# Issuing the probability-times-value matmuls of an attention kernel for two slots at a time

## The chip, the cores and the metric

One core of a Trainium2 chip runs the whole program. The metric is the device time of one execution in microseconds (us), lower is better; the kernel before has a median of 3506.85 us over three executions.

## What is computed

The reference is a residual block of two parts. Inputs are x of shape (4, 1024, 128), in float32.

```python
x = x + attn(layernorm(x))        # 16 heads of 8 channels, each row of the softmax over 1024 keys
x = x + cells(layernorm(x))       # six nodes in a chain
# each node c of the second part, from earlier nodes:
q = ew[c, 0] * (nodes[in_q] @ We[eq] + be[eq])
k = ew[c, 1] * (nodes[in_k] @ We[ek] + be[ek])
v = ew[c, 2] * (nodes[in_v] @ We[ev] + be[ev])
o = mha(q, k, v, Wq[c], Wk[c], Wv[c], Wo[c])      # 8 heads of 16 channels
nodes[c] = act_w[c] * o + q
```

Every attention is softmax(QK) times V over 1024 tokens. In the shapes run, the batch has 4 entries.

## The kernel before

**Steps and slots.** The work is cut into 32 steps (`STEPS`): 8 for the first attention (4 batch entries, 8 of its 16 heads at a time) and 24 for the six nodes (6 times 4 batch entries). A step is one attention of 8 heads over 1024 queries and 1024 keys. It is software-pipelined over iterations g: iteration g projects k and q of step g+2, finds the row maxima and projects v of step g+1, computes scores, exponentials and probability times value of step g, and normalises and projects the output of step g-1. Most iterations come out of two hardware loops whose body is two iterations (`LOOPS`, line 168).

An iteration has 32 slots n. A slot stands for 4 heads, 512 queries and 128 keys. The order of TensorE's instructions is written out by hand in its `body` (from line 770). For each half of a slot it issues

- the chores of that half (`chores`, line 96: the projections k, q1, q, v, out at slots 2, 4, 6, 11, 15, between the halves; `mrow`, which turns the maxima into rows, at slots 1 and 20, ahead of the first half),
- two score matmuls (`score`, L744): keys times queries, bf16, 128x512, into one of the three PSUM banks of `sc`,
- one pair of maxima matmuls (`max_scores`, L753): queries times all 1024 keys, bf16, for one of the 64 (head, block of queries) of the next step, into one of the two regions of the PSUM tile `ring`, in turn with the chores.

After both halves come the probability-times-value matmuls of an earlier slot (`pv`, L766): four heads, each a 128x32 weight block of `v_sb` against 128x512 of `probs`, in float32, into 32 partitions each of the one PSUM bank `acc`, which sums up over 8 slots. The table is

```python
def pv_slots(g, n):
    t = n - 2
    return [t] if (has_b(g) if t >= 0 else has_out(g)) else []
```

so slot n issues the `pv` of slot n-2.

**Who waits for whom.** ScalarE takes the exponential of each score bank (L842, four a slot) into `probs`, a ring of four slots. `score` i waits until exponential i-3 is done, since it takes that one's bank. ScalarE's exponential of slot n waits until the `pv` of slot n-4 is done. When 8 slots are summed, ScalarE copies `acc` to `ctx_t` (L861, `contexts`), between the first and the second exponential of slots 10, 18 and 26, and of slot 2 of the next iteration (`AT_DEN`); the first `pv` of the next 8 slots waits for that copy (`acc_free`). VectorE reduces every filled maxima region (L1141, two a slot) and evacuates the projections (L981, L975, L1128). A matmul that claims a `ring` region waits until the region filled two uses earlier is evacuated (`claim`, semaphores `ring_free0` and `ring_free1`).

Of the kernel before, what the change touches and what calls it, by code (L numbers as in the profile page):

```python
# [42 lines left out]
STEPS = ATTN_STEPS + NODES * B  # L43
SLOTS = 32
PRING = 4

AT_MROW1, AT_K, AT_Q1, AT_Q, AT_V, AT_OUT, AT_T1, AT_MROW0, AT_T2 = 1, 2, 4, 6, 11, 15, 17, 20, 29
AT_DEN, AT_RDEN = 2, 8  # L50


def has_b(g):
    return 0 <= g < STEPS
# [10 lines left out]
def has_out(g):  # L65
    return 0 <= g - 1 < STEPS


def tail(g):

    s = g - 1
    if 0 <= s < ATTN_STEPS:
        return "mid" if s % 2 else ""
    return "last" if STEPS - B <= s < STEPS else ""
# [11 lines left out]
def first_chores(g, n):  # L86

    return [use for use in chores(g, n) if use[0] == "mrow"]


def mid_chores(g, n):

    return [use for use in chores(g, n) if use[0] != "mrow"]
# [24 lines left out]

def pv_slots(g, n):

    t = n - 2
    return [t] if (has_b(g) if t >= 0 else has_out(g)) else []


G0 = -2
# [3 lines left out]
def per_iteration(g):  # L129
    b, m, a, o, t = has_b(g), has_max(g), has_proj(g), has_out(g), tail(g)  # L130
    return {
        "scores": 4 * SLOTS * b,
        "pv": sum(len(pv_slots(g, n)) for n in range(SLOTS)),
        "acc": 3 * b + o,
        "ring": len(ring_uses(g)),
        "proj": 1 * a,
        "mrow": b + m,
        "out": 1 * o,
        "tail": 1 * bool(t),
        "mid": 1 * (t == "mid"),  # L140
        "last": 1 * (t == "last"),
        "loads": 16 * (3 * (has_proj(g) and g > G0) + 2 * has_max(g) + 2 * has_out(g)),
    }
# [10 lines left out]
def value(name, g, pair=None, add=0, times=1):  # L154

    v = times * TOTAL[g][name] + add
    if pair is None:
        return v
    return v + times * (TOTAL[g + 2][name] - TOTAL[g][name]) * pair
# [11 lines left out]
def iterations(eng, body, first=G0, last=STEPS):  # L171

    g = first
    while g <= last:
        loop = next((l for l in LOOPS if l[0] == g), None)
        if loop:
            with eng.Fori(0, loop[1]) as pair:
                body(g, pair)
                body(g + 1, pair)
            g += 2 * loop[1]  # L180
        else:
            body(g, None)
            g += 1
# [13 lines left out]
def preln_attention_cell(nc, x, Wq, bq, Wk, bk, Wv, bv, Wo, bo, ew, act_w, We, be, fWq, fWk, fWv, fWo, ln_g, ln_b, out):  # L197
# [23 lines left out]
    with ExitStack() as ctx:  # L221
        def sb(name, shape, dt=F32):
            return ctx.enter_context(nc.sbuf_tensor(name, shape, dt))
# [8 lines left out]
        q_aug = sb("q_aug", [128, 2, HEADS, S], BF16)  # L232
        probs = sb("probs", [128, PRING, GROUP, 512])
        v_sb = sb("v_sb", [128, 2, NB, HEADS, 32])
# [100 lines left out]
        def filled(eng, g, pair, use):  # L335

            at, r = ring_use(g, use)
            eng.wait_ge(s["ring_full"], value("ring", g, pair, at + 1))
            return ring[:, r], ring_free[r]
# [39 lines left out]
        def flat(region):  # L379
            return region.rearrange("p a b -> p (a b)")  # L380
# [265 lines left out]
        def _(pe):  # L646
# [110 lines left out]
            def pv(g, pair, t):  # L757
# [7 lines left out]
                for j in range(GROUP):  # L765
                    last = pe.matmul(acc[32 * j:32 * j + 32, :], v_sb[:, par, kc, GROUP * hg + j, :],  # L766
                                     probs[:, t_in % PRING, j, :], start=kc == 0, stop=kc == 7)
                last.then_inc(s["pv_done"], 1)

            def body(g, pair):  # L770
                for n in range(SLOTS):
                    if has_max(g) and n % 16 == 0:
                        pe.wait_ge(aug_loaded[n // 16], aug_value(g, pair))
                    if has_b(g) and n % 16 == 0:
                        pe.wait_ge(mrow_loaded[n // 16], mrow_value(g, pair))
                    for half in range(2):
                        for use in (first_chores, mid_chores)[half](g, n):
                            chore(g, pair, use)
                        if has_b(g):
                            score(g, pair, n, 2 * half)  # L780
                            score(g, pair, n, 2 * half + 1)
                        if has_max(g):
                            max_scores(g, pair, 2 * n + half)
                    for t in pv_slots(g, n):
                        pv(g, pair, t)
# [28 lines left out]
        @block.scalar  # L814
        def _(act):
            def deviation(b):
                act.wait_ge(s["var_ready"], b + 1)
                act.activation(sd[:, :], var[:, :], ACT.Sqrt).then_inc(s["sd_done"], 1)

            def chore(g, pair, use):  # L820
                if use[0] == "t2":
                    region, free = filled(act, g, pair, use)
                    act.activation(rest_t[:, :], flat(region), ACT.Copy).then_inc(free, 1)
                elif use[0] == "mrow":
                    region, free = filled(act, g, pair, use)
                    act.activation(mrow_sb[0:96 + 3 * GROUP, use[1], :], region[0:96 + 3 * GROUP, 0, 0:S // 4],  # L826
                                   ACT.Copy).then_inc(free, 1)

            def body(g, pair):
                for n in range(SLOTS):  # L830
                    for use in first_chores(g, n):
                        chore(g, pair, use)
                    if has_b(g):

                        if n >= PRING or has_out(g):
                            act.wait_ge(s["pv_done"], value("pv", g, pair, n - PRING + 1 + 2 * has_out(g)))
                        for j in range(GROUP):
                            if j == 1:
                                contexts(g, pair, n)
                            i = 4 * n + j  # L840
                            act.wait_ge(s["scores_ready"], value("scores", g, pair, i + 1))
                            act.activation(probs[:, n % PRING, j, :], sc[:, i % 3, :], ACT.Exp).then_inc(s["exp_done"], 1)  # L842
                    else:
                        contexts(g, pair, n)
                    for use in mid_chores(g, n):
                        chore(g, pair, use)
                    if tail(g) and n == AT_T1 + 6:
                        act.wait_ge(s["var_ready"], value("tail", g, pair, B + 1))
                        act.activation(sd[:, :], var[:, :], ACT.Sqrt).then_inc(s["sd_done"], 1)  # L849

            def contexts(g, pair, n):
                if n == AT_DEN and has_out(g):
                    context(g, pair, (g - 1) % 2, 3, 2)
                if n in (10, 18, 26) and has_b(g):
                    q = n // 8 - 1
                    context(g, pair, g % 2, q, 8 * (q + 1) + 2 * has_out(g))

            def context(g, pair, par, q, pvs):

                act.wait_ge(s["pv_done"], value("pv", g, pair, pvs))  # L860
                act.activation(ctx_t[:, par, q // 2, 512 * (q % 2):512 * (q % 2) + 512], acc[:, :],  # L861
                               ACT.Copy).then_inc(s["acc_free"], 1)

            deviation(0)
            body(G0, None)
            for b in range(1, B):
                deviation(b)
            act.wait_ge(s["prep_evac"], len(JOBS))
            act.wait_ge(s["prep_stored"], 16 * N_STORED)
            act.wait_ge(s["prep_x_stored"], 16 * (N_STORED1 + 6))  # L870
            iterations(act, body, G0 + 1)
# [294 lines left out]
```

## Time and profile before

| what | value |
|---|---|
| median of 3 executions | 3506.85 us |
| lowest, highest | 3502.83, 3507.28 us |
| profiled execution, first to last instruction (its span) | 3508.8 us |
| TensorE busy | 95% |
| VectorE, ScalarE, GpSimd busy | 78%, 64%, 22% |
| mean granted TensorE clock | 0.965 of full |

For the profiled execution the profile gives its span and no separate device time; the span is 1.95 us above the median. PE is TensorE's matmuls, PEld its weight loads, DVE VectorE, ACT ScalarE, POOL GpSimd, SP the engine that issues the DMAs. "Busy" of PE is overlapped: matmuls are pipelined, so the recorded durations of neighbours overlap, and the distance from one start to the next is what an instruction costs there.

### The profile page before, as it was taken

The page shows a single profiled execution, that of the slowest core. Times are in us where ns is not written, and L with a number is a line of the kernel's source. Part 1 is how long each engine was busy: PE and PEld are TensorE (multiplying, and loading weights), DVE is VectorE, ACT ScalarE, POOL GpSimd, SP SyncE. Part 2 cuts the span into 40 slices and gives each one's busy share as a digit, 9 for nine tenths or more (in the row PEclk, how much of TensorE's full clock was granted, in tenths as well). Part 3 has the DMA queues.
Part 4 walks back from the last instruction along what each step waited for, and adds up shares of the span by engine and source line. Part 5 has one row for each costly group of instructions (what it writes and reads, how often), then busy time and mean ns, then how long its engine had stood idle before and what let it go on. Part 6 is the DMA issues. An engine that isn't in the chain of part 4 may idle for free.

```text
span 3508.8 us, 59852 instructions
## 1 busy us (share of the span) xinstructions
PE 3331.0 (95%) x18157; PEld 1048.5 (30%) x18157; DVE 2749.8 (78%) x2714; ACT 2245.2 (64%) x4321; POOL 760.0 (22%) x618
## 2 busy tenths in 40 slices
PE   4899999999999999999999999999999999999984
PEld 3123323233233333333333333323333332333221
DVE  7888878878788887878788788878878787888842
ACT  0066666666666766666676666767666676766674
POOL 1212202122112122211212222121222212222110
PEclk7599999999999999999999999999999999999997
DMA  8523334343244444344444433444344344434201
GB/s 194 108 72 75 81 77 102 79 114 69 82 85 103 93 96 75 90 83 82 103 93 93 76 92 80 89 96 99 88 101 77 71 103 82 102 87 73 52 28 32
DMA packets 172234, 304.94 MB, mean 87 GB/s; under 512 B 36762, under 2 KB 67118, under 8 KB 171694
## 3 DMA queue, kind: packets, MB, share of 16 engines
q1 hardware_dynamic: 171886, 300.59, 39.6%
q8 instruction: 183, 3.00, 0.4%
q14 instruction: 165, 1.35, 0.2%
HBM read 203.99 MB, written 96.49 MB: 86 GB/s over the span
## 4 chain that ended last, share of the span: by engine, by line
PE 90%; DVE 5%; issue 3%; ACT 1%; DMA 1%; SPq 0%; ACTq 0%; DVEq 0%
PE acc L766 29%; PE sc L744 28%; PE ring L753 25%; PE ring L690 5%; DVE mx L1141 3%; PE ring L708 2%; PE ring L724 2%; ACT probs L842 1%; DMA xt<-rest_t 1%; DVE xhat L1105 0%; PE ring L734 0%; PE ring L716 0%; DMA res_sb<-resid 0%; ACT L849 0%; ACT L842 0%
## 5 line engine op out<-in xcount | busy, mean ns | idle before, releaser
L1141 DVE TENSOR_REDUCE mx<-ring 128x1 f32<-128x1024 f32 x2048 | 2430.3, 1219 | 539.2 <-PE ring L753 534.9
L842 ACT ACTIVATE probs<-sc 128x512 f32<-128x512 f32 x4096 | 2149.2, 601 | 1024.0 <-PE sc L744 1021.6
L744 PE MATMUL sc<-q_aug,k_aug 99*128 99x512 bf16 x4096 | 1248.0, 385 | 60.3 <-issue 37.6
L753 PE MATMUL ring<-k_aug,q_aug 96*128 96x512 bf16 x4096 | 1256.0, 388 | 35.0 <-DVE mx L1141 25.7
L766 PE MATMUL acc<-probs,v_sb 128*32 128x512 f32 x8192 | 1102.6, 611 | 0.7 <-ACT ctx_t L861 0.7
L744 PEld LDWEIGHTS sc<-q_aug,k_aug 99*128 99x128 bf16 x4096 | 316.0, 97 | 1330.7 <-ACT probs L842 1085.1
L753 PEld LDWEIGHTS ring<-k_aug,q_aug 96*128 96x128 bf16 x4096 | 393.2, 99 | 464.0 <-DVE mx L1141 102.4
L363 POOL CAST msp<-mx 128x32 bf16<-128x32 f32 x64 | 13.4, 209 | 1531.0 <-DVE mx L1141 1530.9
L902 POOL TENSOR_TENSOR ctx_t<-ctx_t,rden_b 128x2048 f32<-128x2048 f32 x32 | 145.0, 4532 | 747.3 <-DMA rden_b<-rdens 747.3
L766 PEld LDWEIGHTS acc<-probs,v_sb 128*32 128x32 f32 x8192 | 162.1, 108 | 434.2 <-ACT probs L842 316.3
L981 DVE TENSOR_SCALAR q<-ring,w_a 128x1024 f32<-128x1024 f32 x62 | 79.6, 1284 | 35.0 <-PE ring L690 35.0
L826 ACT ACTIVATE mrow_sb<-ring 108x256 bf16<-108x256 f32 x64 | 24.6, 384 | 121.3 <-PE ring L716 121.2
L363 POOL CAST ksp<-k 128x1024 bf16<-128x1024 f32 x31 | 32.1, 1036 | 307.1 <-DVE k L981 306.9
L1128 DVE SCALAR_TENSOR_TENSOR node_t<-ring,w_o,res_sb 128x1024 f32<-128x1024 f32 x32 | 41.1, 1284 | 63.2 <-PE ring L724 63.2
L724 PE MATMUL ring<-ctx_t,w_o 128*128 128x512 f32 x128 | 62.0, 607 | 21.5 <-issue 21.5
L861 ACT ACTIVATE ctx_t<-acc 128x512 f32<-128x512 f32 x128 | 75.7, 591 | 1.8 <-PE acc L766 1.8
L904 POOL TENSOR_TENSOR ctx_t<-ctx_t 128x1024 f32<-128x1024 f32 x32 | 75.4, 2356 | 2.5
L370 POOL TENSOR_TENSOR qsp<-rest,qsp 128x1024 bf16<-128x1024 f32 x32 | 69.1, 2160 | 2.6
L365 POOL TENSOR_TENSOR rest<-q,qsp 128x1024 f32<-128x1024 f32 x32 | 69.0, 2156 | 2.6
L365 POOL TENSOR_TENSOR rest<-k,ksp 128x1024 f32<-128x1024 f32 x31 | 66.2, 2135 | 2.5
L370 POOL TENSOR_TENSOR ksp<-rest,ksp 128x1024 bf16<-128x1024 f32 x31 | 65.9, 2125 | 2.5
L708 PEld LDWEIGHTS ring<-w_v,xv 128*128 128x128 f32 x512 | 63.2, 195 | 6.1 <-issue 3.6
(118 smaller groups left out, 955.5 us busy)
## 6 DMA issues: line engine op xcount, KB each, us to landing
k_aug<-parts_k SPq DMA_DIRECT2D x384, 128.0 KB, 6.5
q_aug<-parts_q SPq DMA_DIRECT2D x384, 128.0 KB, 7.1
parts_k<-ksp SPq DMA_DIRECT2D x32, 768.0 KB, 4.3
parts_q<-qsp SPq DMA_DIRECT2D x32, 768.0 KB, 3.6
resid<-q SPq DMA_DIRECT2D x32, 512.0 KB, 2.8
xv<-xt SPq DMA_DIRECT2D x32, 512.0 KB, 5.1
res_sb<-resid SPq DMA_DIRECT2D x32, 512.0 KB, 5.6
rden_b<-rdens SPq DMA_DIRECT2D x256, 64.0 KB, 2.3
```

What stands on the lines that cost most here:

```text
L365: eng.tensor_tensor(tmp, src, parts[0], ALU.subtract).then_inc(step, 1)
L370: eng.tensor_tensor(parts[2], tmp, parts[1], ALU.subtract).then_inc(done, 1)
L690: last = pe.matmul(region[:, half, :], w, src[:, 512 * half:512 * half + 512], start=True, stop=True)
L708: last = pe.matmul(region[:, k // 4, 128 * (k % 4):128 * (k % 4) + 128], xv[:, 128 * k:128 * k + 128], w_v[:, :], start=True, stop=True)
L724: last = pe.matmul(region[:, half, :], w_o[:, 0:D], ctx_t[:, (g - 1) % 2, 0, 512 * half:512 * half + 512], start=True, stop=True)
L744: pe.matmul(sc[:, i % 3, :], k_aug[0:KM, g % 2, h, 128 * kc:128 * kc + 128], q_aug[0:KM, g % 2, h, 512 * qh:512 * qh + 512], start=True, s ...
L753: last = pe.matmul(region[:, half, :], q_aug[0:KR, par, h, 128 * qb:128 * qb + 128], k_aug[0:KR, par, h, 512 * half:512 * half + 512], sta ...
L766: last = pe.matmul(acc[32 * j:32 * j + 32, :], v_sb[:, par, kc, GROUP * hg + j, :], probs[:, t_in % PRING, j, :], start=kc == 0, stop=kc == 7)
L842: act.activation(probs[:, n % PRING, j, :], sc[:, i % 3, :], ACT.Exp).then_inc(s["exp_done"], 1)
L902: pool.tensor_tensor(part, part, rden_b[:, :, :], ALU.mult).then_inc(s["ctx_step"], 1)
L981: dve.tensor_scalar(tile[:, :], flat(region), w[:, 3 * D + col:3 * D + col + 1], None, ALU.add).then_inc(free, 1)
L1141: dve.tensor_reduce(mx[:, u // 32, u % 32 // 4, u % 4:u % 4 + 1], region, AX.XY, ALU.max).then_inc(free, 1)
```

## The change

The `pv` matmuls of two slots are issued together at the end of every even slot: at the end of slot n those of slots n-2 and n-1. Odd slots have none. The copies of `acc` move one slot earlier on ScalarE, to slots 9, 17, 25 and 1. Everything else is as it was.

```diff
+PV_BATCH = 2
-AT_DEN, AT_RDEN = 2, 8
+AT_DEN, AT_RDEN = 1, 8
+AT_CONTEXT = (9, 17, 25)
...
 def pv_slots(g, n):
-    t = n - 2
-    return [t] if (has_b(g) if t >= 0 else has_out(g)) else []
+    if n % PV_BATCH:
+        return []
+    if not (has_b(g) if n else has_out(g)):
+        return []
+    return list(range(n - PV_BATCH, n))
...
-                if n in (10, 18, 26) and has_b(g):
+                if n in AT_CONTEXT and has_b(g):
```

TensorE, two slots without a chore (slots 7 and 8 of the first iteration with scores). Before, `sc` rows are the scores, `ring` rows the maxima, `acc` rows `pv`:

```order
L744 MATMUL sc<-q_aug,k_aug 128x512 x2
L753 MATMUL ring<-k_aug,q_aug 128x512 x2
L744 MATMUL sc<-q_aug,k_aug 128x512 x2
L753 MATMUL ring<-k_aug,q_aug 128x512 x2
L766 MATMUL acc<-probs,v_sb 32x512 x4
L744 MATMUL sc<-q_aug,k_aug 128x512 x2
L753 MATMUL ring<-k_aug,q_aug 128x512 x2
L744 MATMUL sc<-q_aug,k_aug 128x512 x2
L753 MATMUL ring<-k_aug,q_aug 128x512 x2
L766 MATMUL acc<-probs,v_sb 32x512 x4
```

The same two slots with the change (its lines are 5 further down):

```order
L749 MATMUL sc<-q_aug,k_aug 128x512 x2
L758 MATMUL ring<-k_aug,q_aug 128x512 x2
L749 MATMUL sc<-q_aug,k_aug 128x512 x2
L758 MATMUL ring<-k_aug,q_aug 128x512 x2
L749 MATMUL sc<-q_aug,k_aug 128x512 x2
L758 MATMUL ring<-k_aug,q_aug 128x512 x2
L749 MATMUL sc<-q_aug,k_aug 128x512 x2
L758 MATMUL ring<-k_aug,q_aug 128x512 x2
L771 MATMUL acc<-probs,v_sb 32x512 x8
```

Four groups of scores and maxima now stand in one row, with no `acc` matmuls among them, and eight `acc` matmuls follow.

TensorE again, slots 5 and 6, where the projection of q stands between the halves of slot 6. With the change:

```order
L749 MATMUL sc<-q_aug,k_aug 128x512 x2
L758 MATMUL ring<-k_aug,q_aug 128x512 x2
L749 MATMUL sc<-q_aug,k_aug 128x512 x2
L758 MATMUL ring<-k_aug,q_aug 128x512 x2
L749 MATMUL sc<-q_aug,k_aug 128x512 x2
L758 MATMUL ring<-k_aug,q_aug 128x512 x2
L695 MATMUL ring<-q,w_a 128x512 x2
L749 MATMUL sc<-q_aug,k_aug 128x512 x2
L758 MATMUL ring<-k_aug,q_aug 128x512 x2
L771 MATMUL acc<-probs,v_sb 32x512 x8
```

Before, four `acc` matmuls stood behind the fourth of these rows; now the projection is the fourth use of the ring after the last `acc` matmuls.

## Rows read from the trace of the kernel before

**Rows 1.** The page: span, busy time, granted clock by slice, chain by engine.

```profile
span 3508.8 us, 59852 instructions
...
PE 3331.0 (95%) x18157; PEld 1048.5 (30%) x18157; DVE 2749.8 (78%) x2714; ACT 2245.2 (64%) x4321; POOL 760.0 (22%) x618
...
PEclk7599999999999999999999999999999999999997
...
PE 90%; DVE 5%; issue 3%; ACT 1%; DMA 1%; SPq 0%; ACTq 0%; DVEq 0%
```

**Rows 2.** The page's groups: operation and count, busy and mean, idle before it and releaser.

```profile
L1141 DVE TENSOR_REDUCE mx<-ring 128x1 f32<-128x1024 f32 x2048 | 2430.3, 1219 | 539.2 <-PE ring L753 534.9
...
L753 PE MATMUL ring<-k_aug,q_aug 96*128 96x512 bf16 x4096 | 1256.0, 388 | 35.0 <-DVE mx L1141 25.7
```

**Rows 3.** Timeline, one slot in mid-kernel: start us, duration us, engine, operation, count.

```profile
1500.52 0.60 PE L744 MATMUL sc<-q_aug,k_aug 99*128 99x512 bf16 x2
...
1500.94 2.07 ACT L842 ACTIVATE probs<-sc 128x512 f32<-128x512 f32 x4 [0.77 <-PE sc L744]
1500.96 0.60 PE L753 MATMUL ring<-k_aug,q_aug 96*128 96x512 bf16 x2
...
1501.40 0.60 PE L744 MATMUL sc<-q_aug,k_aug 99*128 99x512 bf16 x2
...
1501.60 2.36 DVE L1141 TENSOR_REDUCE mx<-ring 128x1 f32<-128x1024 f32 x2 [0.48 <-PE ring L753]
...
1501.83 0.59 PE L753 MATMUL ring<-k_aug,q_aug 96*128 96x512 bf16 x2
...
1502.36 1.06 PE L766 MATMUL acc<-probs,v_sb 128*32 128x512 f32 x8
...
1503.35 0.60 PE L744 MATMUL sc<-q_aug,k_aug 99*128 99x512 bf16 x2
```

**Rows 4.** Timeline of a narrower window: the second four records of that slot's `pv`.

```profile
1502.81 0.61 PE L766 MATMUL acc<-probs,v_sb 128*32 128x512 f32 x4
```

**Rows 5.** Timeline, an early iteration that has maxima and no scores.

```profile
129.69 4.70 DVE L1141 TENSOR_REDUCE mx<-ring 128x1 f32<-128x1024 f32 x4
...
130.96 0.60 PE L753 MATMUL ring<-k_aug,q_aug 96*128 96x512 bf16 x2 [0.53 <-DVE mx L1141]
...
132.09 1.74 PE L753 MATMUL ring<-k_aug,q_aug 96*128 96x512 bf16 x3 [0.53 <-DVE mx L1141]
```

**Rows 6.** Timeline, the last iteration with scores, which has no maxima.

```profile
3382.20 2.06 ACT L842 ACTIVATE probs<-sc 128x512 f32<-128x512 f32 x4
...
3382.86 0.39 PE L744 MATMUL sc<-q_aug,k_aug 99*128 99x512 bf16 x1 [0.32 <-ACT probs L842]
```

**Rows 7.** Timeline, mid-kernel: a slot with a projection between its halves.

```profile
1548.54 1.88 PE L690 MATMUL ring<-xq,w_a 128*128 128x512 f32 x4
...
1550.25 0.60 PE L744 MATMUL sc<-q_aug,k_aug 99*128 99x512 bf16 x2
...
1550.45 1.28 DVE L981 TENSOR_SCALAR q<-ring,w_a 128x1024 f32<-128x1024 f32 x1 [0.49 <-PE ring L690]
```

**Rows 8.** Timeline, ScalarE's exponentials before and after a copy of `acc`.

```profile
1568.53 0.60 ACT L842 ACTIVATE probs<-sc 128x512 f32<-128x512 f32 x1 [0.77 <-PE sc L744]
...
1569.50 1.58 ACT L842 ACTIVATE probs<-sc 128x512 f32<-128x512 f32 x3
```

**Rows 9.** Timeline, mid-kernel: from a slot's `pv` over `mrow` to the next maxima.

```profile
1598.94 1.06 PE L766 MATMUL acc<-probs,v_sb 128*32 128x512 f32 x8
...
1600.59 0.61 PE L753 MATMUL ring<-k_aug,q_aug 96*128 96x512 bf16 x2
```

**Rows 10.** Timeline, first slot behind a loop's end: first scores and `pv`.

```profile
1531.59 1.03 PE L744 MATMUL sc<-q_aug,k_aug 99*128 99x512 bf16 x2 [2.67 <-issue]
...
1535.11 1.94 PE L766 MATMUL acc<-probs,v_sb 128*32 128x512 f32 x8
```

**Rows 11.** Windows, the last iteration with scores: stretch, length, busy us, clock, DMA.

```profile
3385.00:3457.00 72.00, 60.92 (x333) 14.17 (x333) 11.54 (x32) 60.26 (x115) 8.78 (x3) 0.98 0.11 33
```

## The prediction

> **What bounds the kernel now.** I read the page first. TensorE is busy 95% of a span of 3508.8 us and holds 90% of the chain that ended last; VectorE is at 78% and ScalarE at 64% [rows 1]. By that alone the kernel is TensorE-bound, and whatever takes TensorE's time away is gain. The groups say the same: the 4096 maxima matmuls had 35.0 us of idle time before them in all, 25.7 us of it for VectorE [rows 2]. But a share of the span does not tell how close the second engine is inside a slot, so the timeline of one slot comes next [rows 3]. Counted from its first score, the maxima start at 0.44, the next scores at 0.88, the next maxima at 1.31, the `pv` at 1.84, the next slot at 2.83 us. VectorE starts the first reduction 0.64 after the first maxima, and the two take 2.36; a single one has a mean of 1.22 [rows 2], so one follows another at 2.36 − 1.22 = 1.14. ScalarE starts the first exponential 0.42 after the score, and four take 2.07: at 0.60 for the last, one follows another at (2.07 − 0.60) / 3 = 0.49. So of 2.83 us VectorE needs 2.28 and ScalarE 1.96. Both fit, **but only because every slot's `pv` is a pause of 1.52 us (from 1.31 to 2.83) in which no new maxima or scores come**, and they catch up. Without it, a half slot takes TensorE 0.87 us (1.74 a slot, two reductions at 2.28, four exponentials at 1.96): in a run of scores and maxima both others are slower than TensorE.
>
> Two more prices are needed, what a full buffer costs. Where TensorE waited for VectorE, the reductions began at 129.69, and the maxima that needed the region of the one begun then started at 130.96: **a region is free again 1.27 us after its reduction starts**; the next came at 132.09, 1.13 later, VectorE's pace [rows 5]. Where it waited for ScalarE, an exponential began at 3382.20 and the score that needed its bank at 3382.86: a bank is free 0.66 after its exponential starts [rows 6].
>
> **The gain.** Maxima follow scores by 0.43 or 0.44, scores follow maxima by 0.44, but `pv` follows maxima by 0.53: 0.09 more for going over to the 32-column blocks [rows 3]. The second half of a `pv` starts 0.45 after the first [rows 4], so `pv` itself costs 0.90, and the scores come 0.99 after its start: 0.09 for going back. Of two slots, one change each way goes: 0.18 us a pair. The trace has no two `pv` in a row, so I bound it: nothing, if the next block of weights for the same columns costs as much as the change did; twice as much, 0.36, if more of `pv` overlaps. I take 0.18, the row's own value. The Trainium skill, TensorEngine Tiling (Array Packing), Key Properties, says that changing the tiling mode drains TensorE; by that rule 0.18 is a drain and goes, which the rows bear out in sign.
>
> **The cost, in a pair without chores.** Walk slots n (odd) and n+1 from the first score at 0. Unhindered, maxima start at 0.44, 1.31, 2.18, 3.05, `pv` at 3.05 + 0.53 = 3.58, the next pair at 3.58 + 0.90 + 0.99 = 5.47, against 2 × 2.83 = 5.66; I go on with 5.66 − 0.18 = 5.48, the difference being rounding. VectorE begins its reductions at 1.08, then 1.08 + 1.14 = 2.22. The third maxima need the first region: 1.08 + 1.27 = 2.35 instead of 2.18. The fourth need the second: **2.22 + 1.27 = 3.49 instead of 3.05, 0.44 late**. The pair then takes 5.48 + 0.44 = 5.92 instead of 5.66: **+0.26**. ScalarE asks for less: the eighth score needs the fifth exponential, 0.42 + 4 × 0.48 + 0.66 = 3.01 instead of 2.83 (0.18 late, inside the 0.44). VectorE's third and fourth reductions start at 3.36 and 4.50 and end by 5.72, ahead of the next pair's first claim at 5.92 + 0.44, so nothing adds up from pair to pair.
>
> **Pairs with a chore** (an iteration has 16 pairs: slots 1 and 2, ..., 31 and 0):
>
> - k, q1 and q stand behind the third maxima and claim the second region, so they wait to 3.49 instead of 2.61: 0.88 late. The fourth maxima are 1.71 further on [rows 7] and wait no more. 0.88 − 0.18 = +0.70, three times: +2.10.
> - v and out stand behind the first maxima. The evacuation starts 1.91 after the chore [rows 7], at 0.88 + 1.91 = 2.79, and holds VectorE 1.20 (the time of such an operation, 1.28, less the overlap of 0.08 that reductions show). The second reduction starts at 3.99, the fourth maxima at 5.26 instead of 3.05 + 1.71 = 4.76: 0.50 late, +0.32, twice: +0.64.
> - `mrow` at slot 20 claims the first region; the third maxima are then the second region's, 3.49 instead of 2.18 + 0.22 (`pv` to maxima 1.65 with `mrow` [rows 9], 1.43 without [rows 3]) = 2.40: 1.09 late, +0.91. `mrow` at slot 1 comes first in its pair, shifts all of it alike, and costs nothing new.
> - The `acc` copies in slots 9, 17 and 25 push every later exponential: 0.97 between two instead of 0.49, 0.48 more [rows 8]. The eighth score is then at 3.01 + 0.48 = 3.49 and the fourth maxima 0.22 behind it, 3.71: 0.66 late, +0.48, three times: +1.44. The fourth copy (slot 1) is in the pair with k, hidden by the 0.88.
> - The seven others: 7 × 0.26 = +1.82.
>
> **The waits that move cost nothing.** `pv` of slot n-1 at the end of slot n needs the exponentials of slot n-1; the scores of slot n have already waited for those. `probs` of slot n-4 are released at the end of slot n-2 or earlier, as before. Each copy of `acc` has one slot more to the `pv` that waits for it, and the denominators' DMAs behind the slot-1 copy start earlier. No DMA, no GpSimd work and no amount of work changes.
>
> **Sum.** 2.10 + 0.64 + 0.91 + 1.44 + 1.82 = 6.91 us an iteration. 31 iterations have scores and maxima: +214. The 14 ends of hardware loop bodies, where TensorE idles 2.67 us [rows 10], let VectorE catch up inside a pair: 14 × 0.44 = −6. Iterations with layernorm work on VectorE and ScalarE stall there already, and part of my stalls falls into theirs: −2, an allowance. The last iteration with scores has no maxima and is held by ScalarE: as plain pairs, 16 × 0.26 = +4. Together +210: span 3719, and as the median stood 2 us below the span, **3717 us** (+6.0%).
>
> **Rivals.** A measurement of this kernel tells 0.2%, 7 us, from no change.
>
> - *The buffers carry the run; faster.* If two regions and three banks hide the pair, the 0.18 stands alone: 16 × 32 × 0.18 = −92, 3415 us. It decides at the fourth maxima: they would have to be less than 0.18 late, so the second reduction at 1.96, an interval of 0.88 between reductions. For it: TensorE waits for VectorE only 25.7 us now [rows 2]. Against: the interval is 1.14 [rows 3] and 1.13 [rows 5]. 3%.
> - *ScalarE alone binds.* 0.18 late against 0.18 gained: plain pairs come out even, copies add 3 × 0.48 an iteration, 3507 + 31 × 1.44 = 3552. Needs VectorE's interval as above. 2%.
> - *Only plain stalls.* Chores leave VectorE more time than I give it and cost 0.26 a pair like the others: 31 × 16 × 0.26 = +129, 3636. 6%.
> - *No gain.* Two `pv` in a row cost what they did apart: 0.18 × 16 × 31 = 89 more, 3806. 6%.
> - *The clock falls.* After an idle 2.67 us the granted clock was at its lower level, 1.2 GHz: from scores to `pv` 3.52 us [rows 10] against 1.84 [rows 3]. Were half of all slots so, TensorE would need about half as long again, some 5000 us. Against: in the last iteration TensorE was busy 60.92 of 72 us, with waits like that of [rows 6], at a clock of 0.98 [rows 11]; here it waits 0.44 in 5.92. 2%. The Trainium skill, TensorE: Matmul & The Clock Gate, A second HAM failure mode, describes a kernel whose small idle times around PSUM buffers made the clock swing between its levels; the row just named speaks against it here.
> - *My forecast*, 81%.
>
> **How the numbers follow.** The gain's bounds (0 and 0.36 a pair) move 3717 to 3806 and 3628; half of that either way, with a fifth of the chores' 5.1 us an iteration (31 × 1.0), gives 3650 to 3790, which takes in the forecast nearly whole and part of "only plain stalls" and "no gain". Faster is the first rival, 3%; a result within 0.2% needs a stall that just equals the gain, 2%; slower 95%.
>
> **What would show it.** In a plain pair of the changed kernel: maxima at 0.44, 1.31, 2.35, 3.49, `pv` starting 0.53 behind, a second group of eight 0.91 after the first, a period of 5.92. The idle time before the maxima with VectorE as releaser grows from 25.7 us to over 100 (less than the sum of the lateness, since part of it is recorded as the matmuls before draining); in the pairs with k, q1, q a wait of about 0.7 stands ahead of the projection. TensorE's busy share falls, VectorE's busy time stays at 2750 us. Wrong would be: a pair below 5.66, reductions that stay idle between pairs for as long as before, the lower clock outside the loops' ends, or waits that name ScalarE ahead of VectorE.

## The result, and the profile after

| | before | after |
|---|---|---|
| median of 4 executions each | 3507.07 us | 3764.77 us |
| lowest, highest | 3502.83, 3510.3 us | 3763.85, 3768.41 us |
| span of the profiled execution | 3508.8 us | 3762.7 us |

The ratio is 1.0736, with a 95% interval of 1.0721 to 1.0751: 7.4% slower. The forecast was 3717 us, slower, in a range of 3650 to 3790. Sign and mechanism were right, the loss was 258 us where 210 were forecast.

The page of the changed kernel, the lines that answer to [rows 1] and [rows 2] (engine, busy us, share, instructions; the chain by engine; groups with busy us, mean ns, idle before and releaser):

```profile
PE 3431.3 (91%) x18157; PEld 1091.0 (29%) x18157; DVE 2718.1 (72%) x2714; ACT 2205.2 (59%) x4321; POOL 759.4 (20%) x618
...
PE 61%; DVE 17%; issue 15%; ACT 6%; DMA 1%; DVEq 0%; ACTq 0%; SPq 0%
...
L1146 DVE TENSOR_REDUCE mx<-ring 128x1 f32<-128x1024 f32 x2048 | 2399.0, 1218 | 774.7 <-PE ring L758 774.4
...
L758 PE MATMUL ring<-k_aug,q_aug 96*128 96x512 bf16 x4096 | 1265.5, 391 | 77.8 <-DVE mx L1146 43.4
```

The chain is the line to read. TensorE held 90% of it, and now holds 61%; VectorE went from 5% to 17%, ScalarE from 1% to 6%, and "issue", time for which the profile names no releaser, from 3% to 15%. The instructions are the same in number, and VectorE, ScalarE and GpSimd are busy for no longer than before; TensorE's recorded busy time grew by 100 us, as part of its waiting and all of its time at a lower clock are recorded as busy (numbers below). Both helpers have *more* idle time than before (VectorE 775 us before its reductions, 539 in [rows 2]), and are nevertheless waited for: the idle time lies in another place than the need.

The timeline of one plain pair, slots 27 and 28 of the eighth iteration with scores (start us, duration us, engine, operation, count), which answers to [rows 3]:

```profile
1071.18 0.60 PE L749 MATMUL sc<-q_aug,k_aug 99*128 99x512 bf16 x2
1071.61 4.03 ACT L847 ACTIVATE probs<-sc 128x512 f32<-128x512 f32 x8 [1.62 <-PE sc L749]
1071.62 0.60 PE L758 MATMUL ring<-k_aug,q_aug 96*128 96x512 bf16 x2
...
1072.26 4.62 DVE L1146 TENSOR_REDUCE mx<-ring 128x1 f32<-128x1024 f32 x4 [1.45 <-PE ring L758]
1072.49 0.60 PE L758 MATMUL ring<-k_aug,q_aug 96*128 96x512 bf16 x2
...
1073.54 0.61 PE L758 MATMUL ring<-k_aug,q_aug 96*128 96x512 bf16 x2
...
1074.67 0.60 PE L758 MATMUL ring<-k_aug,q_aug 96*128 96x512 bf16 x2
1075.21 1.92 PE L771 MATMUL acc<-probs,v_sb 128*32 128x512 f32 x16
1077.06 0.61 PE L749 MATMUL sc<-q_aug,k_aug 99*128 99x512 bf16 x2
```

From the pair's start the maxima stand at 0.44, 1.31, 2.36 and 3.49, `pv` at 4.03, the next pair at 5.88. The walk had said 0.44, 1.31, 2.35, 3.49, 4.02 and 5.92. ScalarE takes eight exponentials and VectorE four reductions in one stretch each without a gap, then both idle while `pv` runs (1.62 and 1.45 us ahead of the two rows above). The two groups of `pv` and the way back take 1.85, not 1.89: the second group costs about 0.04 less than a group of its own.

A pair with a projection (slots 5 and 6):

```profile
1885.45 0.60 PE L758 MATMUL ring<-k_aug,q_aug 96*128 96x512 bf16 x2
1886.58 1.98 PE L695 MATMUL ring<-q,w_a 128*128 128x512 f32 x4 [0.52 <-DVE mx L1146]
1888.40 0.60 PE L749 MATMUL sc<-q_aug,k_aug 99*128 99x512 bf16 x2
```

The projection starts 1.13 after the third maxima, where 0.44 would do: the wait of 0.7 that the prediction named.

All pairs of one iteration that holds neither a loop's end nor layernorm work (the 29th with scores), from the starts of the slots' first scores, in us:

| pairs | before | forecast | after |
|---|---|---|---|
| plain (7 and 8, and five more) | 5.67 | +0.26 | 5.88 (+0.21) |
| with a copy of `acc` (9 and 10, two more) | 5.67 | +0.48 | 6.14 (+0.47) |
| k, q1, q | 7.50, 7.39, 7.39 | +0.70 each | 8.19, 8.12, 8.19 (+0.69, +0.73, +0.80) |
| v, out | 7.45, 7.39 | +0.32 each | 7.73, 7.66 (+0.28, +0.27) |
| `mrow` at slot 20 | 5.89 | +0.91 | 6.75 (+0.86) |
| 31 and 0 | 5.84 | +0.26 | 6.14 (+0.30) |
| the whole iteration | 99.78 | +6.91 | 106.58 (+6.80) |

The last row is counted from slot 0 to slot 0, the pairs from odd slot to odd slot, so that their sum is 0.1 us off it.

### The profile page after: what moved, and what is told of

Read it like the earlier page. It is cut to its first block, busy times and chain, and to the rows that moved or that the text cites. A ratio compares the mean times of both kernels' runs of the same rounds, so it can differ in the third digit from the quotient of the medians.

```text
span 3762.7 us, 59852 instructions
## 1 busy us (share of the span) xinstructions
PE 3431.3 (91%) x18157; PEld 1091.0 (29%) x18157; DVE 2718.1 (72%) x2714; ACT 2205.2 (59%) x4321; POOL 759.4 (20%) x618
## 4 chain that ended last, share of the span: by engine, by line
PE 61%; DVE 17%; issue 15%; ACT 6%; DMA 1%; DVEq 0%; ACTq 0%; SPq 0%
PE acc L771 26%; DVE mx L1146 14%; PE ring L758 14%; PE sc L749 12%; PE ring L695 5%; ACT probs L847 4%; PE ring L713 2%; PE ring L729 2%; ACT ctx_t L866 1%; DMA xt<-rest_t 1%; DVE v_sb L980 0%; DVE xhat L1110 0%; DVEq L343 0%; DMA res_sb<-resid 0%; ACTq L846 0%
## 5 line engine op out<-in xcount | busy, mean ns | idle before, releaser
L1146 DVE TENSOR_REDUCE mx<-ring 128x1 f32<-128x1024 f32 x2048 | 2399.0, 1218 | 774.7 <-PE ring L758 774.4
L847 ACT ACTIVATE probs<-sc 128x512 f32<-128x512 f32 x4096 | 2110.7, 619 | 1295.9 <-PE sc L749 1294.0
L749 PE MATMUL sc<-q_aug,k_aug 99*128 99x512 bf16 x4096 | 1317.6, 387 | 115.9 <-issue 48.7
L758 PE MATMUL ring<-k_aug,q_aug 96*128 96x512 bf16 x4096 | 1265.5, 391 | 77.8 <-DVE mx L1146 43.4
L771 PE MATMUL acc<-probs,v_sb 128*32 128x512 f32 x8192 | 1015.7, 614 | 0.1
L749 PEld LDWEIGHTS sc<-q_aug,k_aug 99*128 99x128 bf16 x4096 | 353.0, 97 | 1273.0 <-ACT probs L847 625.0
L758 PEld LDWEIGHTS ring<-k_aug,q_aug 96*128 96x128 bf16 x4096 | 350.3, 99 | 548.8 <-DVE mx L1146 259.2
L771 PEld LDWEIGHTS acc<-probs,v_sb 128*32 128x32 f32 x8192 | 217.5, 111 | 544.5 <-issue 323.3
L695 PE MATMUL ring<-q,w_a 128*128 128x512 f32 x124 | 62.6, 628 | 17.8 <-DVE mx L1146 17.8
L695 PE MATMUL ring<-xq,w_a 128*128 128x512 f32 x124 | 63.3, 634 | 15.8 <-DVE mx L1146 15.7
L695 PE MATMUL ring<-xk,w_a 128*128 128x512 f32 x124 | 63.7, 638 | 8.6 <-DVE mx L1146 3.7
```

The costliest lines, as they stand in the source:

```text
L695: last = pe.matmul(region[:, half, :], w, src[:, 512 * half:512 * half + 512], start=True, stop=True)
L749: pe.matmul(sc[:, i % 3, :], k_aug[0:KM, g % 2, h, 128 * kc:128 * kc + 128], q_aug[0:KM, g % 2, h, 512 * qh:512 * qh + 512], start=True, s ...
L758: last = pe.matmul(region[:, half, :], q_aug[0:KR, par, h, 128 * qb:128 * qb + 128], k_aug[0:KR, par, h, 512 * half:512 * half + 512], sta ...
L1146: dve.tensor_reduce(mx[:, u // 32, u % 32 // 4, u % 4:u % 4 + 1], region, AX.XY, ALU.max).then_inc(free, 1)
```

## The experiments

### One helper relieved, then both

Which helper makes TensorE wait, and is there a gain on TensorE at all? In these kernels TensorE's work stays whole. Reductions read one half of the maxima's columns, or exponentials take one half of the scores, or both: the other half of that work is left out, each in the changed kernel and two also in the kernel before.

```diff
-                dve.tensor_reduce(mx[...], region, AX.XY, ALU.max)
+                dve.tensor_reduce(mx[...], region[:, 0:1, :], AX.XY, ALU.max)
...
-                            act.activation(probs[:, n % PRING, j, :], sc[:, i % 3, :], ACT.Exp)
+                            act.activation(probs[:, n % PRING, j, 0:256], sc[:, i % 3, 0:256], ACT.Exp, scale=0.0)
...
-                    last = pe.matmul(acc[32 * j:32 * j + 32, :], v_sb[...],
-                                     probs[:, t_in % PRING, j, :], ...)
+                    last = pe.matmul(acc[32 * j:32 * j + 32, :].rearrange("p (a b) -> p a b", a=2), v_sb[...],
+                                     probs[:, t_in % PRING, j:j + 1, 0:256].broadcast_to([128, 2, 256]), ...)
```

With halved reductions alone, the exponentials keep their size and take the scale of 0.

> The kernel before, with each maxima reduction reading only the first 512 of its 1024 columns, and every exponential taken with a scale of 0, so that it doesn't depend on the maxima: half of the maxima and the dependence of the softmax on the scores are left out, all TensorE work stays. Control for the next run. My theory (VectorE's reductions hide beside TensorE here): 3507 us within 10, since VectorE waits for TensorE in a plain slot. Rival (VectorE already holds this kernel back): below 3480.

> The changed kernel with the same halved reductions and exponentials of scale 0. My theory (the ring of maxima regions binds in the run between two groups of pv matmuls, ScalarE comes second): a plain pair falls from 5.88 to about 5.62 us (eighth score 0.18 late, second group 0.03 cheaper than forecast), pairs with k, q1, q from 8.12 to about 7.35, pairs with a copy of acc stay at 6.14; in all about 3600 us. Rival (the loss is ScalarE's, or TensorE's own): stays within 20 us of 3765.

> The kernel before, with halved reductions and with exponentials of only 256 of 512 columns (scale 0; the pv matmuls read these 256 columns twice), so half of the maxima and half of the exponentials are left out, all TensorE work stays. Control for the next run. My theory: a plain slot stays at 2.83 us, in all 3470 to 3507 (the stalls in the layernorm and last iterations shrink).

> The changed kernel with the same two halvings. My theory (the gain on TensorE is real, 0.18 to 0.21 us a pair, and only VectorE and ScalarE hide it): a plain pair of 5.45 us, in all some 75 to 105 us BELOW the previous run (16 x 31 x 0.21 = 104, less up to 25 for the loops' ends). Rival (two groups of pv in a row cost what they cost apart): equal to the previous run.

> The changed kernel with full reductions, but exponentials of only 256 of 512 columns (scale 0; the pv matmuls read these 256 columns twice): half of the exponentials are left out. My theory (VectorE's two regions bind a plain pair): plain pairs stay at 5.88 us, pairs with a copy of acc fall from 6.14 to 5.88, in all about 3725 us. Rival (ScalarE's three banks bind): a plain pair falls to about 5.45, in all near 3550.

| kernel | median us | to the kernel before on the same chip | plain pair us |
|---|---|---|---|
| before, halved reductions | 3464.56 | 0.9888 (0.9865 to 0.9911) | 5.67 |
| changed, halved reductions | 3556.11 | 1.0148 (1.0125 to 1.0171) | 5.65 |
| before, both halved | 3420.62 | 0.9763 (0.9743 to 0.9782) | 5.67 |
| changed, both halved | 3414.96 | 0.9746 (0.9726 to 0.9766) | 5.42 |
| changed, halved exponentials | 3700.08 | 1.0565 (1.0542 to 1.0588) | 5.88 |

Beside all experiments of this section and the next ones the kernel before measured 3504.9 to 3506.8 us, so that medians can be compared across them.

The plain pair of the changed kernel with halved reductions, timeline as above:

```profile
1765.23 0.60 PE L749 MATMUL sc<-q_aug,k_aug 99*128 99x512 bf16 x2
1765.65 4.03 ACT L847 ACTIVATE probs<-sc 128x512 f32<-128x512 f32 x8 [1.74 <-PE sc L749]
...
1768.15 0.69 DVE L1146 TENSOR_REDUCE mx<-ring 128x1 f32<-128x512 f32 x1 [0.28 <-PE ring L758]
1768.49 0.60 PE L758 MATMUL ring<-k_aug,q_aug 96*128 96x512 bf16 x2
...
1769.02 1.92 PE L771 MATMUL acc<-probs,v_sb 128*32 128x512 f32 x16
...
1770.88 0.61 PE L749 MATMUL sc<-q_aug,k_aug 99*128 99x512 bf16 x2
```

VectorE now idles between reductions, and the fourth maxima stand at 3.26 instead of 3.49; ScalarE still has eight exponentials without a gap, and they hold the pair at 5.65. With halved exponentials alone nothing moves in a plain pair (5.88), only the pairs with a copy of `acc` come down to 5.88, and the stalls around layernorm and in the last iteration shrink. With both halved:

```profile
1709.45 0.61 PE L749 MATMUL sc<-q_aug,k_aug 99*128 99x512 bf16 x2
...
1712.49 0.59 PE L758 MATMUL ring<-k_aug,q_aug 96*128 96x512 bf16 x2
...
1713.02 1.92 PE L771 MATMUL acc<-probs,v_sb 128*32 128x512 f32 x16
...
1714.87 0.60 PE L749 MATMUL sc<-q_aug,k_aug 99*128 99x512 bf16 x2
```

The fourth maxima stand at 3.04, unhindered, the pair takes 5.42: **the gain on TensorE is real, 5.67 − 5.42 = 0.25 us a pair** (0.18 forecast). It shows in the nine pairs that have neither a projection nor `mrow`; pairs with a projection stay within 0.06 us of the control, and that with `mrow` is 0.17 longer, for reasons that no run separates. So VectorE's two regions bind first, ScalarE's three banks second, as walked; the order of the limits is shown, not argued. The plain pairs came out as expected, the totals did not. With halved reductions all kernels are 28 to 34 us faster ahead of the slots: the iterations before the first scores are paced by VectorE (first scores at 143 to 149 us instead of 176 to 178), which I had left out. With it, the kernel before with halved reductions is within its expectation and the changed one within 12 us of its 3600; the kernel before with both halved stays 16 us under its range, since its layernorm and last iterations shrank by more than I had allowed for. With halved exponentials the changed kernel was 25 us under its 3725, since the last iteration (76.7 us instead of 92.3) and the layernorm stalls shrank more than I had allowed for. And with both halved the changed kernel should have been 75 to 105 us below its control, but was 6 us below, which is within the noise: the quiet iteration is 2.13 us shorter (99.56 to 97.43), 66 us in 31, but iterations with a loop's end or layernorm work gave nearly all of it back (below). So faster helpers alone would not have made the pairs pay.

### The copies of `acc` one slot later

```diff
-AT_DEN, AT_RDEN = 1, 8
-AT_CONTEXT = (9, 17, 25)
+AT_DEN, AT_RDEN = 2, 8
+AT_CONTEXT = (10, 18, 26)
```

> The changed kernel with the copies of acc back in slots 10, 18, 26 and 2. My theory: in the second slot of a pair the copy comes behind the fifth exponential, which is the one the eighth score waits for, so it pushes no score; the pv waits for it no longer than it waits anyway. Pairs with a copy fall from 6.14 to 5.88: 3 x 0.26 x 31 = 24 us less, 3741. Rival (the pv matmuls now wait for the copy): no change or slower than 3765.

Measured: 3735.8 us, ratio to before 1.0659 (1.0640 to 1.0679), 29 us less than the changed kernel. Slots 9 and 10, timeline:

```profile
1885.87 2.56 ACT L847 ACTIVATE probs<-sc 128x512 f32<-128x512 f32 x5 [1.86 <-PE sc L749]
...
1888.27 0.64 ACT L866 ACTIVATE ctx_t<-acc 128x512 f32<-128x512 f32 x1
1888.75 1.63 ACT L847 ACTIVATE probs<-sc 128x512 f32<-128x512 f32 x3
```

The copy stands behind the fifth exponential, as the expectation said, and the pair takes 5.88. So of the change's two parts, the earlier copies were a loss by themselves, 29 of the 258 us: they stood ahead of the second exponential of a run of eight. These two places are the only ones measured.

### The projections in odd slots

```diff
-AT_MROW1, AT_K, AT_Q1, AT_Q, AT_V, ... = 1, 2, 4, 6, 11, ...
+AT_MROW1, AT_K, AT_Q1, AT_Q, AT_V, ... = 1, 3, 5, 7, 11, ...
```

> The changed kernel with the projections k, q1, q in slots 3, 5, 7 instead of 2, 4, 6, so that they stand behind the first maxima of a run and not behind the third. My theory: they claim a region that is free, and cost like the v projection (pair +0.28 instead of +0.74): 3 x 0.45 x 31 = 42 us less, 3723. Rival (a chore costs the same wherever it stands in the run): 3765.

Measured: 3720.0 us, ratio 1.0619 (1.0599 to 1.0640), 45 us less. A pair with k, q1 or q takes 7.66 instead of 8.12 to 8.19, the same as the pair with out. The pair of slots 1 and 2 has lost its projection and takes 6.14, not 5.88: the copy of `acc` in slot 1 is no longer hidden. Timeline, with q1:

```profile
1859.50 0.60 PE L758 MATMUL ring<-k_aug,q_aug 96*128 96x512 bf16 x2
1859.94 1.88 PE L695 MATMUL ring<-xq,w_a 128*128 128x512 f32 x4
```

The projection follows the first maxima by 0.44, with no wait. What a chore costs depends on its place in the run.

### The square root behind slot 24

```diff
-                    if tail(g) and n == AT_T1 + 6:
+                    if tail(g) and n == AT_T1 + 7:
```

The kernel has a square root in the iterations with layernorm work, for which ScalarE loads one table and then another to come back to the exponential. In the changed kernel it stands in the middle of a run. Timeline of the changed kernel there:

```profile
1169.80 1.28 ACT L854 ACT_TABLE_LOAD   x1
1170.09 0.38 PE L749 MATMUL sc<-q_aug,k_aug 99*128 99x512 bf16 x1
1171.09 0.21 ACT L854 ACTIVATE sd<-var 128x8 f32<-128x8 f32 x1
1171.32 1.28 ACT L847 ACT_TABLE_LOAD   x1
1172.61 2.06 ACT L847 ACTIVATE probs<-sc 128x512 f32<-128x512 f32 x4
1173.27 0.61 PE L749 MATMUL sc<-q_aug,k_aug 99*128 99x512 bf16 x1 [2.79 <-ACT probs L847]
...
1174.66 3.64 PE L771 MATMUL acc<-probs,v_sb 128*32 128x512 f32 x16
1178.24 1.03 PE L749 MATMUL sc<-q_aug,k_aug 99*128 99x512 bf16 x2
```

TensorE waits 2.79 us, and the 16 `pv` records then take 3.64 us instead of 1.92: the granted clock has fallen to its lower level, 1.2 GHz (0.50 over these records). In the kernel before, a `pv` covers part of the loads, and the same place has a wait of 1.75 us and no fall:

```profile
1095.18 1.07 PE L766 MATMUL acc<-probs,v_sb 128*32 128x512 f32 x8
1095.72 1.28 ACT L849 ACT_TABLE_LOAD   x1
...
1099.19 0.39 PE L744 MATMUL sc<-q_aug,k_aug 99*128 99x512 bf16 x1 [1.75 <-ACT probs L842]
1099.42 0.60 PE L753 MATMUL ring<-k_aug,q_aug 96*128 96x512 bf16 x2
1099.94 1.06 PE L766 MATMUL acc<-probs,v_sb 128*32 128x512 f32 x8
```

That holds for the four roots of the first loop. At that of a late iteration the kernel before waits 1.89 us, and there the clock falls too:

```profile
3239.88 0.39 PE L744 MATMUL sc<-q_aug,k_aug 99*128 99x512 bf16 x1 [1.89 <-ACT probs L842]
...
3240.63 1.64 PE L766 MATMUL acc<-probs,v_sb 128*32 128x512 f32 x8
```

> The changed kernel with ScalarE's square root, for which it loads two tables (2.77 us in all), behind the exponentials of slot 24 instead of slot 23, where two groups of pv matmuls cover it. Theory: in slot 23 it stands in the middle of a run, TensorE waits 2.79 us and then runs some us at the lower clock; moved, each of the 8 iterations with it gets 2 to 5 us shorter: 3725 to 3750. Rival (the wait only moves to VectorE, whose reciprocal needs the root one slot later): within 5 us of 3765.

Measured: 3726.9 us, ratio 1.0637 (1.0618 to 1.0657), 38 us less. With the root behind slot 24, the loads run beside `pv`:

```profile
1156.04 1.92 PE L771 MATMUL acc<-probs,v_sb 128*32 128x512 f32 x16
1156.49 1.28 ACT L854 ACT_TABLE_LOAD   x1
...
1159.95 0.39 PE L749 MATMUL sc<-q_aug,k_aug 99*128 99x512 bf16 x1 [0.80 <-ACT probs L847]
```

The wait is 0.80 us, and no fall follows here (in another iteration one of 3.4 us does). VectorE's reciprocal, one slot later, did not take the wait over: the wait for VectorE behind the root fell as well, from 2.34 us to 0.89. Over the first ten iterations the changed kernel's excess above its quiet rate, 23.3 us more than that of the kernel before, comes down to 2.1 more.

### All three moves, and no pair over a loop's end

> The changed kernel with all three moves: copies of acc one slot later, projections in odd slots, square root behind slot 24. Theory (each takes away a stall of its own): 3765 - 29 - 45 - 38 = 3653 us, still slower than before by 4%, since the 0.22 us of each plain pair stays. Rival (the stalls overlap, so one move takes what another has taken): 3680 or more.

Measured: 3661.8 us, ratio 1.0459 (1.0424 to 1.0494): 103 us less than the changed kernel, of the 112 that the single moves add up to. They are nearly independent, and together they don't make the pairs pay: the batched kernel stays 4.6% behind.

The second kernel has the late copies and, besides, the table of this diff:

```diff
-    if n % PV_BATCH:
+    if n in (29, 3):
         return []
-    if not (has_b(g) if n else has_out(g)):
+    if n in (30, 31, 0, 1):
+        return [n - 2] if (has_b(g) if n >= 2 else has_out(g)) else []
+    if n % PV_BATCH or not has_b(g):
         return []
     return list(range(n - PV_BATCH, n))
```

> The changed kernel with the copies of acc in slots 10, 18, 26 and 2, and with the pv of slots 28 to 31 issued one slot's at a time at the end of slots 30, 31, 0 and 1 as before the change, so that no pair reaches over the end of a hardware loop's body; all other slots in pairs. Theory: the pair of slots 31 and 0 lost 1.0 to 1.5 us at each of the 14 loop ends, since the pv that stood ahead of the loop's idle time now stands behind it; besides, the pair with k no longer stalls (0.7 us an iteration), nor do two plain pairs (0.22 each). Compared with the run with late copies (3736 us): 31 x 1.1 + 14 x 1.1 = 50 us less, 3686. Rival (loop ends cost the same, only the pairs count): 3700.

Measured: 3698.5 us, ratio 1.0565 (1.0530 to 1.0601). The quiet iteration went from 105.80 to 104.67, 1.13 less as forecast, or 35 us in 31, which accounts for the 37 us below the run with late copies. So the rival was right: a loop's end came down from 5.2 us over the quiet rate to 4.8, where I had put 1.0 to 1.5 less. The `pv` that moved from ahead of the loop's idle time to behind it explains at most 0.4 us of that price.

## Why the prediction was right, and where it was short

**What bounds the kernel: right.** The mean shares said TensorE alone; the reading inside a slot said that both helpers keep up only thanks to the pause that each `pv` gives them. The experiments with halved work show each limit by itself. ScalarE's was priced a little low: at the interval of 0.49 that the prediction read, the eighth score stands at 3.04 and not at 3.01, 0.21 late, and with halved reductions the pair is 0.23 longer than with both halved.

**The gain: right in kind, small in size.** Forecast 0.18 us a pair, measured 0.25 where nothing hides it (5.67 to 5.42). The second group of `pv` costs about 0.86, less than the 0.90 I took, and the rest is within the rounding of the rows. The Trainium skill, TensorEngine Tiling (Array Packing), Key Properties, has the change of tiling mode drain TensorE; half as many changes did give time back, and the price was 0.09 us at each change in [rows 3].

**Plain pairs, copies, chores: right.** +6.91 us an iteration forecast, +6.80 measured; the largest miss of a pair is q, +0.80 for +0.70. In part the errors cancel: six plain pairs lost 0.05 us each less than forecast.

**The sum: its small terms were wrong, two of them in sign.** From slot starts of the two profiled executions, the 253.9 us between the spans divide as follows:

| part | forecast | measured |
|---|---|---|
| 31 iterations at the quiet rate | +214 | +210.8 |
| on top of it, the 18 iterations between the second loop's first and last end (9 ends) | −4 | +9.8 |
| on top of it, the first ten iterations (4 with layernorm work, a whole loop) | −3 | +23.3 |
| on top of it, the last two iterations with maxima (layernorm work) | −1 | +3.3 |
| the last iteration with scores | +4 | +9.6 |
| before the first and after the last slot | 0 | −2.8 |

(The forecast's −6 and −2 are spread over the rows by their counts. Of the 14 loop ends counted, two are exits, which have no such idle time.) The step that failed first is the one that said "part of my stalls falls into theirs", −2 us for the layernorm iterations. It had the sign wrong: a long ScalarE operation in the middle of a run has no `pv` beside it, TensorE's wait grows from 1.75 to 2.79 us, and the clock falls on top. The root's move is worth 38 us by itself, where the sum lacked 44. Of these, 21 lie in the first ten iterations and account for nearly all of the 23.3 there; 14 lie in the last two with maxima, mostly waits that the kernel before has too, and a like move in the kernel before was not run. The other step is "let VectorE catch up inside a pair", −6 us for the loops' ends: nine of them cost 9.8 us more than before instead, and no move changed that much. The last iteration was put at 4 us, as plain pairs, and lost 9.6; it has a root too, and with the root moved it lost 6.0.

**The clock: the rival had a kernel of truth.** In the quiet iteration the clock stays up, and a plain pair takes 5.88 throughout. But I had named the lower clock outside the loops' ends as a sign of being wrong, and it came: between the first scores and 50 us before the end, the trace's clock records show 26 stretches at the lower level, 153.6 us in all, where the kernel before has 14 and 75.1 us (some of these outside loops' ends too). With the root moved they are 18 and 102.4 us. All but one of the 26 stand near a wait of 1.8 us or more, but the length of a wait does not decide by itself: in the kernel before, waits of 2.47, 2.60 and 2.73 us at three loops' ends were followed by no fall, one of 1.89 us at a root was. And the one left lies in the last iteration, behind waits of 0.32 and 0.59 us:

```profile
3652.21 1.86 PE L749 MATMUL sc<-q_aug,k_aug 99*128 99x512 bf16 x4 [0.59 <-ACT probs L847]
3654.00 3.35 PE L771 MATMUL acc<-probs,v_sb 128*32 128x512 f32 x16
```

So my argument from rows of the last iteration, that waits of 0.3 us leave the clock alone, holds for nearly all of them and not for every one. How much of the 258 us is the clock and how much the waits themselves, no run separates.

**Still open.** A loop's end costs 37.8 / 9 = 4.2 us over the quiet rate before and 5.3 after, and in the kernels with both halves cut 2.5 and 5.2. The time at the lower clock moves the same way (30.7 us in the control, 105.8 in the changed one), but no run separates cause and effect here. The recorded wait at these nine ends is 2.5 to 2.8 us before and 3.3 to 3.7 after, and a stretch at the lower level stands at six of them before and at all nine after. The unbatched ends brought the wait back to 2.5 to 2.8, but seven of nine still had such a stretch, and the price was 4.8. Another sign failed: the idle time before the maxima with VectorE as releaser grew from 25.7 us to 43.4 and not to over 100 (37.2 us more stand before projections, 15.2 before `mrow`), and ScalarE's line is slightly longer, 47.2 us, though all of VectorE's together are twice that. Most of the lateness is recorded as TensorE being busy with the matmuls before, 5.81 of 5.88 us in the plain pair above, so that the page's 91% hides it.

## What to carry to other kernels

A busy share averages over the bursts. Before grouping work on the busiest engine, take the longest run without a pause that the new order makes, and walk it with the helpers' intervals and buffer counts: here four reductions in a run need 0.64 + 1.14 + 1.27 us from the first claim to the fourth, where TensorE offers 2.61, and the 0.44 us that are short are more than the 0.25 gained. In such a run the price of a chore or of a long helper operation depends on its place (here 29, 45 and 38 us for three moves), so the places are to be chosen anew; and a wait that grows may be paid for a second time by the clock behind it.

## What the hardware showed that I had not expected

- The same kernel shows waits of 1.75 and of 2.73 us with no fall of TensorE's clock behind them and waits of 1.89 and 2.67 us with one; in the changed kernel a wait of 2.79 us was followed by the lower level, at which 16 `pv` records took 3.64 us instead of 1.92, and once waits of 0.32 and 0.59 us were.
- Two table loads of ScalarE with a root between them took 2.81 us from the first load to the next exponential (1169.80 to 1172.61), so a load costs its 1.28 us and hardly more.
- Two groups of `pv` in a row took 1.85 us to the next scores, where one takes 0.99: the second adds 0.86, under the 0.90 of two halves 0.45 apart [rows 4].
